# A graph network on one core: right rows' small parts and bias from GpSimd to VectorE, and four blocks of the first convolution begun in the network's last steps

## The edit

GpSimd no longer takes part before the gathers. ScalarE puts the right rows into `xr_lo` itself, and VectorE subtracts in place and adds the bias, five blocks at a time, behind the one-hots of each permutation (`beside_pick`; SPLIT_FIRST is 5). The semaphore `matched` and two of four row buffers go. In the network's last steps blocks 2 and 3 are normalised too, and blocks 0 and 1 are transposed and moved to columns, into buffers of their own; block 2 is transposed right behind the last product, into a bank that needs no wait for the outputs.

```diff
-            def split_right(b): ...
-            def add_bias(first, end): ...
-            for nth, (bias_end, split_end) in enumerate(((2 * TWO, SPLIT_FIRST), (NB, NB))):
-                g.wait_ge(matched.sem, nth + 1)
-                add_bias(biased.value, bias_end)
-                while right_split.value < split_end:
-                    split_right(right_split.value)
...
+            first_bank = lambda r: 6 + r if r < 2 else 5 - r % 2
             def turn_of(i, b):
                 r = i * NB + b
                 t.wait_ge(rows3_ready.sem, r + 1)
                 if r < 2:
                     t.wait_ge(rows_moved.sem, NB)
-                elif r < 4:
+                elif r == 3:
                     t.wait_ge(output_added.sem, NB)
-                else:
+                elif r >= 4:
                     t.wait_ge(rows3_moved.sem, r - 1)
-                turn(rows3[b % 2], 4 + 2 * (r < 2) + b % 2, rows3_turned)
+                turn(rows3[b % 2], first_bank(r), rows3_turned)
+            for n in range(LAST_STEP):
...
+                if n == LAST_STEP - 4:
+                    turn_of(0, 0)
+                    turn_of(0, 1)
...
-            turn_of(0, 0)
-            turn_of(0, 1)
             output_product(LAST_STEP)
+            turn_of(0, 2)
...
                     project_of(0, b)
-                    if b + 2 < NB:
+                    if 0 < b and b + 2 < NB:
                         turn_of(0, b + 2)
...
-                        if b >= 2 and side == 1:
-                            a.wait_ge(right_split.sem, b - 1)
-                        a.activation(tile[n % 4][:, 0:D], bank[:, 2 + side, :], ACT.Copy).then_inc(*rows_kept.up())
+                        rows = as_float(xr_lo[:, b, :]) if side else tile[b % 2][:, 0:D]
+                        a.activation(rows, bank[:, 2 + side, :], ACT.Copy).then_inc(*rows_kept.up())
...
# scalar
-            run_steps(LAST_STEP - 6, LAST_STEP)
+            run_steps(LAST_STEP - 6, LAST_STEP - 4)
+            relu_norm(2)
+            relu_norm(3)
+            roots(2)
+            run_steps(LAST_STEP - 4, LAST_STEP - 2)
+            columns_of(0, 0)
+            run_steps(LAST_STEP - 2, LAST_STEP - 1)
+            columns_of(0, 1)
+            run_steps(LAST_STEP - 1, LAST_STEP)
             split_w(0, 0)
             activate(LAST_STEP)
             split_w(0, 1)
-            columns_of(0, 0)
-            relu_norm(2)
-            columns_of(0, 1)
-            roots(1)
             roots(len(GROUPS[2]))
...
+            def beside_pick(first, end):
+                blocks = slice(first, end)
+                v.wait_ge(right_hi.sem, end)
+                v.tensor_tensor(xr_lo[:, blocks, :], as_float(xr_lo[:, blocks, :]), as_float(xr_hi[:, blocks, :]), ALU.subtract)
+                v.tensor_tensor(linear[:, blocks, 1, :], as_float(linear[:, blocks, 1, :]), as_float(linear[:, blocks, 0, :]), ALU.subtract).then_inc(*right_split.up(end - first))
+                v.wait_ge(twice_normed.sem, end)
+                v.wait_ge(d_bias, 32)
+                v.tensor_tensor(state[:, blocks, :], state[:, blocks, :], over(gat_bias, 1, end - first), ALU.add).then_inc(*biased.up(end - first))
...
             hot_batches(0, EP, EJ, place_hi, place_lo)
+            beside_pick(0, SPLIT_FIRST)
             v.wait_ge(picked.sem, BATCHES)
...
             hot_batches(1, P, NC, place_lo, place_hi)
+            beside_pick(SPLIT_FIRST, NB)
             v.wait_ge(picked.sem, 2 * BATCHES)
...
# vector
             run_steps(0, LAST_STEP - 6)
...
+            first = [average_first(0), average_first(1)]
+            normalise_h(first[0], 0)
+            normalise_h(first[1], 1)
+            run_steps(LAST_STEP - 6, LAST_STEP - 4)
+            first = [average_first(2), average_first(3)]
+            run_steps(LAST_STEP - 4, LAST_STEP - 3)
+            normalise_h(first[0], 2)
+            normalise_h(first[1], 3)
+            run_steps(LAST_STEP - 3, LAST_STEP - 1)
+            small_columns(0, 0)
+            run_steps(LAST_STEP - 1, LAST_STEP)
+            small_columns(0, 1)
             split_w(0, 0)
             split_hidden(LAST_STEP)
             split_w(0, 1)
-            small_columns(0, 0)
-            v.wait_ge(first_h.sem, 3)
-            k = averages(h[0])
-            small_columns(0, 1)
-            normalise_h(k, 2)
             add_output(2)
             scales_of_sums(averages_of_sums(GROUPS[2]))
```

More of the change, by code:

```diff
@@ L201, in build @@
         att_linear = plan.take(D)
-        tile = [plan.take(TW) for _ in range(4)]
+        tile = [plan.take(TW) for _ in range(2)]
         scratch = plan.take(NG * (NB - 1) + NG + 4 * NC)
@@ L305, in build @@
         trans_lo = [plan.rounded(f"trans_lo{i}", KC, P) for i in range(2)]
+        EARLY_COLUMNS = 4
+        plan_first = Plan((NB - 2) * D, NB * D)
+        trans3_first = [plan_first.take(KC, P) for _ in range(2)]
+        trans3_of = lambda r: trans3_first[r % 2] if r < EARLY_COLUMNS else trans3
         h = [plan.take(D) for _ in range(2)]
@@ L375, in build @@
         vo, ao, to, go = count("vector_order"), count("scalar_order"), count("tensor_order"), count("gpsimd_order")
-        padded, constants, digits_low, digits_high, eps_ready, matched = count("pad_zero"), count("constants"), count("digits_low"), count("digits_high"), count("eps_ready"), count("matched")
+        padded, constants, digits_low, digits_high, eps_ready = count("pad_zero"), count("constants"), count("digits_low"), count("digits_high"), count("eps_ready")
         vectors_turned, columns_ready = count("vectors_turned"), count("columns_ready")
@@ L443, in sync @@
                 s.wait_ge(tile_ready.sem, 2 * b + 1)
-                s.dma_start(left_table[b * P:(b + 1) * P, :], tile[2 * (b % 2)]).then_inc(d_tile[b % 2], 16)
+                s.dma_start(left_table[b * P:(b + 1) * P, :], tile[b % 2]).then_inc(d_tile[b % 2], 16)
             w1_rows = w_view(ins["L0_gnn_W1"])
@@ L787, in turn_of @@
                     t.wait_ge(rows_moved.sem, NB)
-                elif r < 4:
+                elif r == 3:
                     t.wait_ge(output_added.sem, NB)
-                else:
+                elif r >= 4:
                     t.wait_ge(rows3_moved.sem, r - 1)
-                turn(rows3[b % 2], 4 + 2 * (r < 2) + b % 2, rows3_turned)
+                turn(rows3[b % 2], first_bank(r), rows3_turned)
+            for n in range(LAST_STEP):
+                if n in TURN_AT:
+                    turn_rows(TURN_AT[n])
+                if n == LAST_STEP - 4:
+                    turn_of(0, 0)
+                    turn_of(0, 1)
+                if n == FLAG_AT:
+                    turn_degrees()
+                hidden_product(n + 1)
+                output_product(n)
             def project_of(i, b):
@@ L924, in projections @@
                     a.wait_ge(*rows_kept.now())
-                    a.activation(xr_hi[:, b, :], tile[n % 4][:, 0:D], ACT.Copy)
+                    a.activation(xr_hi[:, b, :], as_float(xr_lo[:, b, :]), ACT.Copy)
                     a.wait_ge(att_projected.sem, b + 1)
-                    for side in range(2):
-                        a.activation(tile[(2 * b + side) % 4][:, D:TW], bank[:, 4 + b % 2, side * HEADS:(side + 1) * HEADS], ACT.Copy).then_inc(*tile_ready.up())
+                    a.activation(tile[b % 2][:, D:TW], bank[:, 4 + b % 2, 0:HEADS], ACT.Copy).then_inc(*tile_ready.up())
+                    a.activation(as_float(linear[:, b, 1, :]), bank[:, 4 + b % 2, HEADS:2 * HEADS], ACT.Copy).then_inc(*tile_ready.up())
                     a.wait_ge(*tile_ready.now())
-                    a.activation(linear[:, b, 0, :], tile[n % 4][:, D:TW], ACT.Copy).then_inc(*right_hi.up())
+                    a.activation(linear[:, b, 0, :], as_float(linear[:, b, 1, :]), ACT.Copy).then_inc(*right_hi.up())
                     yield
@@ L1119, in columns_of @@
                 a.wait_ge(rows3_turned.sem, r + 1)
-                if r:
+                if r == 0:
+                    a.wait_ge(w2_lo_ready.sem, 2 * FC + NB)
+                elif r == EARLY_COLUMNS:
+                    a.wait_ge(w1_lo_ready.sem, len(steps))
+                elif 2 <= r < EARLY_COLUMNS:
+                    a.wait_ge(trans_lo_ready.sem, r - 1)
+                elif r > EARLY_COLUMNS:
                     a.wait_ge(trans_lo_ready.sem, r)
-                else:
-                    a.wait_ge(w1_lo_ready.sem, len(steps))
-                move_turned(trans3, 4 + 2 * (r < 2) + s, ("L1_gnn_ln_g", i * KC), ("L1_gnn_ln_b", i * KC)).then_inc(*rows3_moved.up())
+                move_turned(trans3_of(r), 6 + r if r < 2 else 5 - r % 2, ("L1_gnn_ln_g", i * KC), ("L1_gnn_ln_b", i * KC)).then_inc(*rows3_moved.up())
                 if r >= 2:
@@ L1127, in columns_of @@
                 a.wait_ge(*rows3_moved.now())
-                a.activation(trans_hi[s], trans3, ACT.Copy).then_inc(*trans_hi_ready.up())
```

(27 more changed lines are left out.)

## The computation

```python
h = relu(layernorm(x))                       # 1250 nodes, 512 wide; 20000 edges
# layer 0: attention over edges (GATv2), then a two-layer network
h1 = layernorm(h) * g1 + b1_
xl, xr = h1 @ Wl, h1 @ Wr                    # left rows, right rows
e  = (leaky_relu(xl[src] + xr[dst]) * att).sum(-1)      # per head
a  = softmax of e over the edges of each dst
h  = h + segment_sum(a * xl[src], dst) + gat_bias
h  = h + gelu((layernorm(h) * g2 + b2_) @ W1 + b1) @ W2 + b2
x  = x + h
# layer 1: three graph convolutions
h = relu(layernorm(x))
for i in range(3):
    h = (layernorm(h) * g[i] + b[i]) * norm_src @ W[i]
    h = segment_sum(h[src], dst) * norm_dst + bias[i]    # relu between layers
x = x + h
```

## Where the time went without the edit

| | before |
|---|---|
| time, median of 3 | 1346.38 us |
| profiled execution: time, span | 1350.02 us, 1348.3 us |
| PE busy (share of the span) | 1105.5 us (82%) |
| DVE busy | 1028.1 us (76%) |
| ACT busy | 711.7 us (53%) |
| POOL busy | 443.6 us (33%) |
| granted TensorE clock, mean | 0.898 |

### Profiler output for the unedited kernel

How to read it: one execution, slowest core, us unless ns; L and a number is a source line. 1 busy time by engine, 2 the same in 40 slices (tenths; PEclk the granted TensorE clock), 3 DMA queues, 4 the chain that set the end, 5 groups by cost and what they waited for, 6 DMA issues and landing times.

```text
span 1348.3 us, 15803 instructions
## 1 busy us (share of the span) xinstructions
PE 1105.5 (82%) x4889; PEld 807.9 (60%) x4909; DVE 1028.1 (76%) x1440; ACT 711.7 (53%) x1351; POOL 443.6 (33%) x409
## 2 busy tenths in 40 slices
PE   4969859646655655289999999699999989999998
PEld 2468437535544544245555555488888867788886
DVE  8998999657777777889999999876677655564634
ACT  5500300336555556368888888766555666353430
POOL 2910730555565554366676664000002000000000
PEclk9989879766687587589999999799999999999999
DMA  5000000455565665356666666300000110000002
GB/s 167 32 8 1 24 17 1 130 166 156 166 174 145 168 173 123 90 145 189 188 187 190 189 190 149 133 1 24 0 12 29 38 55 1 32 1 1 1 1 78
DMA packets 41047, 120.53 MB, mean 89 GB/s; under 512 B 6700, under 2 KB 7006, under 8 KB 40964
## 3 DMA queue, kind: packets, MB, share of 16 engines
q0 software_dynamic: 28160, 93.74, 25.4%
q1 hardware_dynamic: 12804, 25.74, 5.6%
HBM read 114.23 MB, written 5.22 MB: 89 GB/s over the span
## 4 chain that ended last, share of the span: by engine, by line
PE 55%; DVE 20%; issue 10%; ACT 9%; another core or an unknown queue 5%; DMA 1%; SPq 0%; ACTq 0%; DVEq 0%
PE bank L824 10%; PE bank L716 9%; PE bank L768 7%; PE bank L754 7%; PE bank L727 6%; PE bank L802 6%; DVE arena L1442 4%; DVE arena L1444 3%; ACT bank L985 3%; PE bank L661 2%; PE bank L610 2%; DVE counts L1225 2%; PE bank L589 2%; PE bank L566 1%
## 5 line engine op out<-in xcount | busy, mean ns | idle before, releaser
L530 POOL DMA_INDIRECT arena<-left_table,arena x352 | 351.0, 997 | 301.4 <-issue 90.4
L661 PE MATMUL bank<-xr_hi,hot_t 128*128 x176 | 103.8, 590 | 121.4 <-ACT bank L985 96.4
L716 PE MATMUL bank<-arena,hot 128*128 128x512 f32 x352 | 177.4, 620 | 4.0 <-DVE den_parts L1532 4.0
L1442 DVE SCALAR_TENSOR_TENSOR arena<-bank,arena 128x1024 f32<-128x1024 f32 x88 | 107.8, 1225 | 75.3 <-PE bank L661 32.5
L1012 ACT ACTIVATE counts<-bank 128x1280 f32 x88 | 108.9, 1237 | 41.3 <-issue 20.2
L661 PEld LDWEIGHTS bank<-xr_hi,hot_t 128*128 128x128 f32 x176 | 46.1, 262 | 135.8 <-issue 129.2
L610 PE MATMUL bank<-arena 125*125 125x160 f16 (+1 forms) x640 | 99.9, 332 | 25.7 <-DVE arena L1283 25.6
L824 PE MATMUL bank<-hw_hi,counts_r 128*128 128x512 f32 (+1 forms) x300 | 119.8, 399 | 1.1 <-DVE arena L1722 1.1
L824 PE MATMUL bank<-hw_lo,counts_r 128*128 128x512 f32 (+1 forms) x300 | 118.0, 393 | 0.0
L727 PE MATMUL bank<-arena 128*128 128x512 bf16 (+1 forms) x508 | 109.3, 347 | 8.1 <-DVE arena L1540 2.4
L970 ACT ACTIVATE arena<-bank,minus_own 128x512 f32<-128x512 f32 x44 | 30.2, 686 | 161.0 <-issue 73.6
(11 more groups left out here) (240 smaller groups left out, 2372.9 us busy)
## 6 DMA issues: line engine op xcount, KB each, us to landing
arena<-left_table,arena POOLq DMA_INDIRECT x352
arena<-in_x_dram SPq DMA_DIRECT2D x18, 256.0 KB, 4.6
arena<-in_L_gnn_W_dram SPq DMA_DIRECT2D x8, 512.0 KB
arena<-in_L_gnn_W_dram SPq DMA_DIRECT2D x2, 1536.0 KB, 10.6
arena<-in_L_gnn_W_dram SPq DMA_DIRECT2D x3, 1024.0 KB, 5.4
left_table<-arena SPq DMA_DIRECT2D x10, 260.0 KB, 2.1
out_dram<-state SPq DMA_DIRECT2D x9, 256.0 KB
arena<-in_L_gnn_Wl_dram SPq DMA_DIRECT2D x1, 1024.0 KB, 10.0
```

Of the source, the lines that this page charges most:

```text
L530: g.indirect_dma_start(out=gathered[n % DEPTH][:, i, :], out_offset=None, in_=left_table, in_offset=bass.IndirectOffsetOnAxis(ap=src_of[:, ...
L661: ins_ = t.matmul(bank[:, 2 * (n % ZRING) + i, :], mine, part[:, bass.ds(at, 1), :].rearrange("p b n -> p (b n)"), start=False, stop=(part ...
L716: t.matmul(bank[:, psum, :], as_float(hot[c % 4]), w[:, i, :], start=(i == 0), stop=(i == 1))
L1442: v.scalar_tensor_tensor(y, bank[:, at:at + 2, :], 0.0, over(att_relu, 1, 2), ALU.max, ALU.mult).then_inc(*rows_weighted.up())
```

## Forecast, written ahead of the run

VectorE was taken to bound the stretch before the gathers, TensorE with its waits the network's end. Net gains of about 8 and about 7.5 us gave 1331 us, range 1324 to 1339.

## Measured

The kernel now needs 2.0% less time.

The changed kernel takes 1321.13 us (median of 8 runs, 1316.89 to 1324.62) against 1346.98 us for the kernel before, run beside it (8 runs, 1344.53 to 1351.08): a ratio of 0.9801, 95% interval 0.9779 to 0.9823. It is 25.9 us faster; 15.4 were forecast, and the time lies 3 us under the range. The profiled execution took 1323.32 us.

The account below looks back on a forecast made before the run.

Parts of the forecast that it names:

- the mechanism: Ahead of the permutations: GpSimd's bias additions stretch VectorE's operations on 128x10 from 0.17 to 1.19 us.
- the second permutation: From the second digit count to the first indirect load, VectorE sets the pace; freeing it of GpSimd returns 6 to 9 us.
- the six: Six inflated small operations on VectorE's own chain after the second digit count, about 1 us each.
- the first permutation: Taking GpSimd out ahead of the first permutation should give about 1 us, since TensorE limits it.
- what VectorE took over: Two operations on 128x2560 at either end, 2.9 us each, inside the 6.39 us wait; cost 0 to 1 us.
- the network's end: Between the last output product and block 2's projection, mostly TensorE waits; starting blocks earlier gains net about 7.5 us.
- The first term: At the network's end, block 2's projection begins 9 us earlier after the last product.
- The 1.2: In the network's last steps, a second pass of ReLU and roots costs 1.2 us of TensorE's time.
- The strongest way to no gain: Inflation not GpSimd's doing and VectorE's added work on the path: 12 us added against 7.5 saved, 1351 us.
- both lumps of 5.9 us: VectorE's added work, two operations on 128x2560 totalling 5.9 us, expected inside its 6.39 us wait for TensorE.

## Review

### Why the direction was right and the size wrong

The main cause: GpSimd's additions and subtractions on the right rows and the bias, which nobody waited for at the time, stretched VectorE's operations, and VectorE set the pace ahead of both permutations. With them gone from GpSimd, VectorE came from the scan of the digit counts to its first one-hots 6.47 us sooner in the first permutation and 9.26 us sooner in the second, 15.7 of the 26.7 us between the two profiled spans. With the changed kernel whole, and GpSimd merely repeating the old operations into columns that nothing reads, 16.8 us came back against a run in which GpSimd did memsets instead (1321.8 and 1305.05 us on one chip). With GpSimd's work moved to VectorE alone, and the network's end left as it was, the kernel took 1314.99 us on that chip, where the kernel before took 1331.17.

**Right: the mechanism and the second permutation.** The prediction read an operation on 10 columns at 1.19 us beside GpSimd and a like one at 0.17 without, counted six such and 2 us in the tree of adds, and said 6 to 9 us. It measured 9.26, just above: 5.9 us in the six, 2.05 in the tree (9.31 to 7.26), and, not counted, 1.0 in the forty operations between the small ones and the tree (12.94 to 11.92) and 0.3 in a wait for TensorE.

**Wrong: the first permutation.** The gain there was put at "about 1, since TensorE limits it", and was 6.47 us. This step failed, and its 5.5 us are about half of the 10.5 by which the whole gain (25.9) passed the forecast (15.4). TensorE does limit the row of batches, 4.89 us each; but what matters is when the row begins, and there TensorE had finished its projections at 69.4 us and stood idle for 10.46 us until VectorE's first one-hots. VectorE had lost there 3.5 us in four small operations (each about 1 us instead of 0.16 to 0.19), 1.0 in a product (6.45 to 5.49) and 2.05 in the tree (7.79 to 5.74), together all of the 6.47. The stretch was costed without its own rows.

**Right, and a little high: what VectorE took over.** Two operations of 2,560 columns were put at 2.9 us each and inside the wait for the last picks, at 0 to 1 us. They took 2.82 each, the wait fell from 6.39 to 0.78 us, and the stage from the first one-hot to the permutation's end stayed at 58.3 us. That the same two operations also fitted in the first permutation, whose wait fell from 5.84 to 0.27 us, was partly luck: the prediction had read only the second wait.

**Right, somewhat low: the network's end.** Block 2's projection was to begin 9 us sooner after the network's last product, less 1.2 for a second pass of ReLU and roots in the steps, about 7.5 net (the two terms make 7.8). The first term measured 9.6 us (18.5 to 9.0). The 1.2 had no row behind it. In the steps, the hidden product behind the two transposes starts 0.87 us late, which is the two transposes themselves, moved there from ahead of the last output product, and the next output product takes 2.33 us instead of 2.08; so the price was about 0.3. From the first output product of the last group of blocks to block 2's projection, it took 74.8 us with the old end (the run with GpSimd's work moved alone) and 65.6 with the new (the run with memsets): 9.2 us. The profiles of the kernels before and after show 7.6, because in that of the change this first output product ran at a granted clock of 0.58 and took 3.83 us instead of 2.34. With the network's end changed alone the kernel took 1320.33 us against 1331.17.

**Not in the sum.** About 1.1 us lie ahead of the first scan and 1.65 between the permutations and the network's last group. The first is there too with the network's end changed alone and GpSimd's work untouched (scan at 32.70 us instead of 33.62), so it does not come from moving GpSimd's work; what it and the second come from stays open.

The strongest way to no gain was that the inflation is not GpSimd's doing and both lumps of 5.9 us that VectorE took over lie on the path. Neither held: the inflation came back with GpSimd's operations, and the lumps lay in VectorE's waits.

The Trainium skill has the rule, in "SBUF — State Buffer", section "Who interferes with whom": VectorE and GpSimd share one pair of ports to the on-chip memory under an exclusive lock, a VectorE instruction with two inputs there contends with a GpSimd instruction that reads there, and not with one that only writes. The trace agrees on both counts, where the run shows them: the product of two operands took 6.47 us beside subtractions and 5.49 us beside a memset, and six additions took 20.69 us beside and behind the scan, where eight memsets were through beside it in 3.33. This rule does not reach all that was lost: four of the six small operations of the second permutation (a cast, a copy and two with a constant, 1.05 to 1.24 us) have one input only. For VectorE's two-port modes the same section says that whoever issues first has the ports for the whole instruction and the other is blocked. In which mode those four ran, no run shows; but VectorE's small operations, of one input and of two, lost about 1 us each, and a GpSimd subtraction of 512 columns that was left alone took 1.26 us, which fits a wait for the rest of one instruction.

### What to carry to other kernels

Work that is off the critical path is not free when it runs on GpSimd beside a chain of VectorE operations that sets the pace: here thirty additions and subtractions, twenty of them of 512 columns, cost about 16 us, although each small VectorE operation alone looked like a trifle, and memsets in their place cost nothing that could be measured. The sign in a profile is an operation that takes 0.17 us in one place and 1.2 us in another with the same shape; count them on every stretch in which the two engines overlap, not only on the one that was opened first. Work that an engine can do itself while it waits for another, as VectorE here in 6 us of waiting for TensorE, cost nothing here, and a pace that TensorE sets from batch to batch says nothing of what its first batch waits for.

### What was not expected of the hardware

The wait for the other engine is booked as busy time, on both sides. GpSimd's subtraction on 8 columns took 0.19 us alone and 5.45 us while VectorE's long products ran, and six additions of 512 columns filled 20.66, where a subtraction of that size took 1.26 alone. VectorE's busy time therefore fell by 3.8 us over the kernel although 11.7 us of work were added to it (twice 5.8).

The losses on VectorE did not go by the time that the two engines overlapped: the scan of 13.49 us kept its length exactly beside GpSimd's additions, which ran some 13 us longer there than six times 1.26, and the short operations behind it paid, six of them by about 1 us each, four beside additions and two beside subtractions. Two short ones in between that read what TensorE had put into its banks lost nothing (0.20 and 0.17 us, as after the change).

The same wait of TensorE for about 1.8 us ahead of the last group's first output product was followed in some runs by matmuls at 0.39 us (granted clock 1.00, that is 2.4 GHz) and in others by 0.63 us (0.58 over the stretch, near the 1.2 GHz level); it did not go by the two halves of the change alone, since of the runs with the new end the one with memsets was at 0.39, and what decides it was not tried.
